# GpSimd takes over the factors and scales of the two attention quantisations

**Profiler page.** One profiled execution on the slowest core, in us unless ns is written; L12 is line 12 of the kernel. 1 busy time (PEld: TensorE's weight loads), 2 busy tenths in 40 slices (PEclk: granted clock), 3 DMA queues, 4 the chain that ended last, 5 costly groups with the idle time before them and its releaser, 6 DMA issues. The chain is left out here.

```text
span 1852.7 us, 38395 instructions
## 1 busy us (share of the span) xinstructions
PE 1607.2 (87%) x10466; PEld 936.1 (51%) x10466; DVE 1540.0 (83%) x3718; ACT 1342.0 (72%) x2701; POOL 982.8 (53%) x1678
## 2 busy tenths in 40 slices
PE   0489999999999999999999999999974888888887
PEld 0144455555455554445555445554432666666665
DVE  4378888888888888888888888888834999999997
ACT  2248877878777787787787787787674777767675
POOL 1335656666566656565656665665433444444443
PEclk9989999999999999999999999999996999999999
DMA  3223332333332333333333333233200010101011
GB/s 142 79 81 94 104 94 81 95 96 93 93 103 81 93 99 89 93 100 89 92 98 83 93 98 98 81 93 96 78 2 34 26 33 25 33 25 33 25 33 34
DMA packets 115014, 139.57 MB, mean 75 GB/s; under 512 B 8581, under 2 KB 101349, under 8 KB 114466
## 3 DMA queue, kind: packets, MB, share of 16 engines
q1 hardware_dynamic: 114978, 139.15, 26.9%
HBM read 68.81 MB, written 70.31 MB: 75 GB/s over the span
## 5 line engine op out<-in xcount | busy, mean ns | idle before, releaser
L717 DVE TENSOR_REDUCE maxima<-maxima_ps 125x1 f32<-125x375 f32 x1536 | 793.3, 541 | 111.4 <-PE maxima_ps L526 103.2
L592 ACT ACTIVATE probs<-scores_ps 125x750 f32<-125x750 f32 x768 | 589.8, 791 | 62.8 <-PE scores_ps L543 59.2
L526 PE MATMUL maxima_ps<-k_stack,q_stack 96*125 96x375 bf16 x1536 | 539.8, 357 | 80.4 <-DVE maxima L717 62.8
L526 PEld LDWEIGHTS maxima_ps<-k_stack,q_stack 96*125 96x125 bf16 x1536 | 207.8, 136 | 453.7 <-DVE maxima L717 342.2
L543 PE MATMUL scores_ps<-q_stack,k_stack 99*125 99x375 bf16 x1536 | 375.6, 326 | 2.0 <-ACT probs L592 1.7
L559 PE MATMUL heads_ps<-probs,values 125*32 125x375 f32 x3072 | 324.6, 495 | 0.0
L543 PEld LDWEIGHTS scores_ps<-q_stack,k_stack 99*125 99x125 bf16 x1536 | 209.4, 138 | 32.2 <-ACT probs L592 7.0
L1323 POOL TENSOR_SCALAR f_product_ints<-f_product,f_product_small 125x1024 f32<-125x1024 f32 x96 | 108.1, 1126 | 214.8 <-DVE f_product_small L1261 210.7
L1125 PE MATMUL gate_up_ps<-f_gu,f_x_ints_t 128*125 128x512 bf16 x768 | 183.6, 382 | 1.2 <-DVE f_product L1246 0.6
L1246 DVE SCALAR_TENSOR_TENSOR f_product<-gate_up_ps,f_gate_up_scale,f_silu 125x512 f32<-125x512 f32 x192 | 135.5, 745 | 18.8 <-ACT f_silu L1188 16.4
L1195 ACT ACTIVATE f_product_t<-turned_ps 128x1000 bf16<-128x1000 f32 x96 | 95.9, 999 | 54.6 <-PE turned_ps L1136 54.6
(11 more groups left out here) (131 smaller groups left out, 2645.9 us busy)
## 6 DMA issues: line engine op xcount, KB each, us to landing
q_stack<-q_scratch SPq DMA_DIRECT2D x64, 562.5 KB, 4.7
q_scratch<-parts SPq DMA_DIRECT2D x64, 281.2 KB, 3.2
k_stack<-k_scratch SPq DMA_DIRECT2D x64, 281.2 KB, 5.2
q_scratch<-parts SPq DMA_DIRECT2D x64, 187.5 KB, 3.8
out<-f_result SPq DMA_DIRECT2D x32, 375.0 KB
k_scratch<-parts SPq DMA_DIRECT2D x32, 281.2 KB, 3.1
x_sb<-x SPq DMA_DIRECT2D x32, 187.5 KB, 4.8
k_scratch<-parts SPq DMA_DIRECT2D x32, 187.5 KB, 3.8
```

What stands on the lines that cost most here:

```text
L526: nc.tensor.matmul(maxima_ps[0:P, u % 2, 0:T], q_stack[parity][0:ROWS, head, tile_cols(t)], k_stack[parity][0:ROWS, head // 2, :], start=T ...
L592: nc.scalar.activation(probs[:, n % TILES, 2 * k:2 * k + 2, :], scores_ps[0:P, k, :, 0:T], ACT.Exp, scale=float(D) ** -0.5).then_inc(probs ...
L717: nc.vector.tensor_reduce(maxima[:, t, head:head + 1], maxima_ps[0:P, u % 2, 0:T], axis=AX.X, op=ALU.max)\
```

**Timings so far.**

| | before |
|---|---|
| median of 3 runs | 1854.07 us |
| profiled execution, its time | 1854.88 us |
| its span in the trace | 1852.7 us |
| TensorE busy | 1607.2 us (87%) |
| VectorE busy | 1540.0 us (83%) |
| ScalarE busy | 1342.0 us (72%) |
| GpSimd busy | 982.8 us (53%) |
| largest group: VectorE's row maxima (L717), 1536 of 541 ns | 793.3 us busy, 111.4 us idle before them |

**Task.**

```python
def rmsnorm(x):
    return x * jax.lax.rsqrt(jnp.mean(jnp.square(x), axis=-1, keepdims=True) + EPS)
def act_quant(x):
    scale = 127.0 / jnp.clip(jnp.max(jnp.abs(x), axis=-1, keepdims=True), 1e-05, None)
    return jnp.clip(jnp.round(x * scale), -128, 127) / scale
def bitlinear(x, w, b):
    xn = rmsnorm(x)
    xq = xn + jax.lax.stop_gradient(act_quant(xn) - xn)
    wq = w + jax.lax.stop_gradient(weight_quant(w) - w)
    return xq @ wq.T + b
...
h = _L0_tok_ref(x, L0_tok_W, L0_tok_b)
h = h + _L0_attn_ref(_layernorm(h, axis=-1), ...)   # bitlinear: q, k, v, and the output
h = h + _L0_ffn_ref(_layernorm(h, axis=-1), ...)
```

**Patch.** VectorE takes the maximum of all three tiles in one instruction, at (7, 1) for the heads and at (8, 1) for the tokens, each followed by a reciprocal. Its factor and scale operations, at (8, 3) and (10, 1), are gone. GpSimd computes them in one chain (`factors`) between the gain and the quantisation, with one factor operation for each tile, and waits for the reciprocal before the power.

```diff
--- before.py
+++ after.py
@@ -357,7 +357,7 @@
         block = ctx.enter_context(nc.Block())
 
         H_STEPS, A_STEPS, SPLIT_STEPS, SHIFT_STEPS = 3, 5, 4, 5
-        SCALE_STEPS = 3
+        SCALE_STEPS, AMAX_STEPS = 3, 2
         SAVE_COUNT = 16 * len(Q_RUNS)
         tile_cols = lambda t: slice(P * t, P * (t + 1))
 
@@ -771,27 +771,12 @@
                         in1=tile, op0=ALU.mult, op1=ALU.add, accum_out=resid_sum[:, bass.ds(o * TILES + t, 1)])
                 last.then_inc(emptied[name], 1)
 
-            def largest(t, src, amax, inverse, done, b):
-
-                nc.vector.tensor_reduce(amax[:, t:t + 1], src[:, t, :], axis=AX.X, op=ALU.max,
+            def largest(src, amax, inverse, done, b):
+
+                nc.vector.tensor_reduce(amax[:, :], src[:, :, :], axis=AX.X, op=ALU.max,
                                         apply_absolute_value=True).then_inc(done, 1)
-                if t == TILES - 1:
-                    dve.wait_ge(done, b * (TILES + 1) + TILES)
-                    nc.vector.reciprocal(inverse, amax[:, :]).then_inc(done, 1)
-
-            def scale_factors(small, gain, amax, scales, weight_steps, done, b):
-
-
-
-                limit, top, inverse, factor = (small[:, small.shape[1] - 4 + i, :] for i in range(4))
-                nc.vector.scalar_tensor_tensor(out=factor, in0=inverse, scalar=127.0, in1=limit,
-                                               op0=ALU.mult, op1=ALU.min).then_inc(done, 1)
-                nc.vector.tensor_tensor(top, gain, amax[:, :], ALU.mult).then_inc(done, 1)
-                dve.wait_ge(done, b * SCALE_STEPS + 2)
-                n = weight_steps.shape[1]
-                nc.vector.scalar_tensor_tensor(
-                    out=scales, in0=top.unsqueeze(1).broadcast_to((P, n, TILES)), scalar=MIN_AMAX,
-                    in1=weight_steps.unsqueeze(2).broadcast_to((P, n, TILES)), op0=ALU.max, op1=ALU.mult).then_inc(done, 1)
+                dve.wait_ge(done, b * AMAX_STEPS + 1)
+                nc.vector.reciprocal(inverse, amax[:, :]).then_inc(done, 1)
 
             def slot(i, it):
                 name = NAME_AT.get(i)
@@ -813,28 +798,17 @@
                 nc.vector.scalar_tensor_tensor(out=attn[:, t, :], in0=attn[:, t, :], scalar=a_small[:, 1, t:t + 1],
                                                in1=vec("ln_b"), op0=ALU.mult, op1=ALU.add).then_inc(a_affine, 1)
 
-            def largest_head(t, o):
-                if t == 0:
-                    dve.wait_ge(a_affine, o * TILES + TILES)
-                largest(t, attn, u_amax, a_small[:, 6, :], u_amax_ready, o)
-
-            def largest_token(t, d):
-                dve.wait_ge(h_centred_ready, d * TILES + t + 1)
-                if t == 0 and (not isinstance(d, int) or d > 0):
+            def largest_heads(_, o):
+                dve.wait_ge(a_affine, o * TILES + TILES)
+                if not isinstance(o, int) or o > 0:
+                    dve.wait_ge(a_scaled, o * SCALE_STEPS)
+                largest(attn, u_amax, a_small[:, 6, :], u_amax_ready, o)
+
+            def largest_tokens(_, d):
+                dve.wait_ge(h_centred_ready, d * TILES + TILES)
+                if not isinstance(d, int) or d > 0:
                     dve.wait_ge(h_scaled, d * SCALE_STEPS)
-                largest(t, h_centred, h_amax, h_small[:, 4, :], h_amax_ready, d)
-
-            def head_factors(_, o):
-                dve.wait_ge(a_step, o * A_STEPS + A_STEPS)
-                dve.wait_ge(u_amax_ready, (o + 1) * (TILES + 1))
-                scale_factors(a_small, a_small[:, 3, :], u_amax, out_scale[:, :, :], w.step[0:P, WO:WO + 1], a_scaled, o)
-
-            def token_factors(_, d):
-                dve.wait_ge(h_step, d * H_STEPS + H_STEPS)
-                dve.wait_ge(h_amax_ready, (d + 1) * (TILES + 1))
-                if not isinstance(d, int) or d > 0:
-                    dve.wait_ge(emptied["qkv2"], d)
-                scale_factors(h_small, h_small[:, 1, :], h_amax, token_scale[:, :, :], w.unit_step[0:P, :], h_scaled, d)
+                largest(h_centred, h_amax, h_small[:, 4, :], h_amax_ready, d)
 
 
 
@@ -844,12 +818,8 @@
                 (5, 0): [(scale_heads, 0, OUTPUT)],
                 (5, 3): [(scale_heads, 2, OUTPUT)],
                 (6, 0): [(scale_heads, 1, OUTPUT)],
-                (7, 1): [(largest_head, 0, OUTPUT), (largest_head, 1, OUTPUT)],
-                (7, 3): [(largest_head, 2, OUTPUT), (largest_token, 1, EMBED)],
-                (8, 0): [(largest_token, 0, EMBED)],
-                (8, 3): [(head_factors, 0, OUTPUT)],
-                (10, 0): [(largest_token, 2, EMBED)],
-                (10, 1): [(token_factors, 0, EMBED)],
+                (7, 1): [(largest_heads, 0, OUTPUT)],
+                (8, 1): [(largest_tokens, 0, EMBED)],
             }
 
             def iteration(it, parity):
@@ -924,20 +894,38 @@
                 wait_alone(pool, split_step[i], step(3), passed)
                 tt(parts[:, i, 2, :], channels[:, i, :], parts[:, i, 1, :], ALU.subtract).then_inc(split_step[i], 1)
 
+            def factors(small, amax, amax_ready, steps, step_count, scaled, scales, weight_step, b, first, last_reader):
+
+                limit, top, inverse, factor = (small[:, small.shape[1] - 4 + i, :] for i in range(4))
+                gain = small[:, small.shape[1] - 5, :]
+                done = lambda k: b * step_count + first + k
+                wait_alone(pool, amax_ready, b * AMAX_STEPS + AMAX_STEPS, passed)
+                wait_alone(pool, steps, done(1), passed)
+                tt(gain, small[:, small.shape[1] - 6, :], half_power, ALU.pow).then_inc(steps, 1)
+                wait_alone(pool, steps, done(2), passed)
+                ts(limit, gain, MAX_FACTOR, 0.0, ALU.mult, ALU.add).then_inc(steps, 1)
+                tt(top, gain, amax[:, :], ALU.mult).then_inc(scaled, 1)
+                wait_alone(pool, steps, done(3), passed)
+                for t in range(TILES):
+                    last = ts(factor[:, t:t + 1], inverse[:, t:t + 1], 127.0, limit[:, t:t + 1], ALU.mult, ALU.min)
+                last.then_inc(scaled, 1)
+                wait_alone(pool, scaled, b * SCALE_STEPS + 1, passed)
+                if not isinstance(b, int) or b > 0:
+                    wait_alone(pool, last_reader, b, passed)
+                ts(scales, top, MIN_AMAX, weight_step, ALU.max, ALU.mult).then_inc(scaled, 1)
+
             def gain_of_tokens(c):
 
 
                 wait_alone(pool, h_squares_ready, c * TILES + TILES, passed)
                 ts(h_small[:, 0, :], h_squares[:, :], (1.0 + LN_EPS) / E, SPREAD * SPREAD * LN_EPS * LN_EPS, ALU.mult, ALU.add)\
                     .then_inc(h_step, 1)
-                pool.wait_ge(h_step, c * H_STEPS + 1)
-                tt(h_small[:, 1, :], h_small[:, 0, :], half_power, ALU.pow).then_inc(h_step, 1)
-                wait_alone(pool, h_step, c * H_STEPS + 2, passed)
-                ts(h_small[:, 2, :], h_small[:, 1, :], MAX_FACTOR, 0.0, ALU.mult, ALU.add).then_inc(h_step, 1)
+                factors(h_small, h_amax, h_amax_ready, h_step, H_STEPS, h_scaled, token_scale[:, 0, :], w.unit_step[0:P, :],
+                        c, 0, emptied["qkv2"])
 
             def quantise_tokens(c):
 
-                wait_alone(pool, h_scaled, c * SCALE_STEPS + 1, passed)
+                wait_alone(pool, h_scaled, c * SCALE_STEPS + 2, passed)
                 for t in range(TILES):
                     last = ts(h_centred[:, t, :], h_centred[:, t, :], h_small[:, 5, t:t + 1], MAGIC, ALU.mult, ALU.add)
                 last.then_inc(h_quantised, 1)
@@ -959,13 +947,11 @@
 
                 wait_alone(pool, u_squares_ready, o * TILES + TILES, passed)
                 ts(a_small[:, 2, :], u_squares[:, :], 1.0 / E, LN_EPS, ALU.mult, ALU.add).then_inc(a_step, 1)
-                pool.wait_ge(a_step, o * A_STEPS + 3)
-                tt(a_small[:, 3, :], a_small[:, 2, :], half_power, ALU.pow).then_inc(a_step, 1)
-                wait_alone(pool, a_step, o * A_STEPS + 4, passed)
-                ts(a_small[:, 4, :], a_small[:, 3, :], MAX_FACTOR, 0.0, ALU.mult, ALU.add).then_inc(a_step, 1)
+                factors(a_small, u_amax, u_amax_ready, a_step, A_STEPS, a_scaled, out_scale[:, 0, :], w.step[0:P, WO:WO + 1],
+                        o, 2, emptied["wo2"])
 
             def quantise_heads(o):
-                wait_alone(pool, a_scaled, o * SCALE_STEPS + 1, passed)
+                wait_alone(pool, a_scaled, o * SCALE_STEPS + 2, passed)
                 for t in range(TILES):
                     last = ts(attn[:, t, :], attn[:, t, :], a_small[:, 7, t:t + 1], MAGIC, ALU.mult, ALU.add)
                 last.then_inc(a_quantised, 1)
```

**Effect.** The edit cost 3.0% of the run time.

The changed kernel takes 1909.67 us (median of 4 runs, 1906.76 to 1917.01) against 1854.88 us before (4 runs): a ratio of 1.0296, with a 95% interval of 1.0273 to 1.0319. It is slower by some 55 us. The profiled execution took 1906.95 us, its span is 1904.8 us.

The account below looks back on a forecast made before the run. TensorE, feeding VectorE through two banks in fixed order, was taken to bound the attention stage; 0.2 to 0.8 us more a pass over 32 passes, about 6 to 26 us, taken as 13 us, gave 1867 us, range 1832 to 1886.

Parts of the forecast that it names:

- the new wait: TensorE's transposes of the quantised heads, free by 0.46 us before, would now wait, coming 0.4 us later than before.
- VectorE's saved work: Six VectorE operations removed per attention pass, about 0.8 us with gaps; behind the transposes only 0.1 to 0.3 us returns.
- its former wait of 0.79 us: The first removed VectorE operation, at (8, 3), waited 0.79 us for GpSimd's limit; the change removes that wait.
- the tokens' chain has room: In the attention stage, the tokens' chain was said to have room until the next pass.
- the sum: All terms in an attention pass: 0.2 to 0.8 us more, over 32 passes about 6 to 26 us, taken as 13 us.
- The chain: GpSimd's work before quantising the heads: some 1.3 us in place of 0.50 us, heads quantised 0.85 us later.
- The spare time of the transposes: TensorE's transposes of the quantised heads came 0.46 us after quantising was done, so were free by that much.
- The gain that VectorE's removed work was to bring behind the transposes: Behind the transposes VectorE does not hold TensorE, so work removed at step 10 gives back only 0.1 to 0.3 us.
- The delay by the undivided maximum: At (7, 1) the undivided maximum with reciprocal keeps the banks 0.5 us longer, delaying step 8's scores, the squares and GpSimd's chain.
- My own terms: Per pass: transposes 0.4 us later, banks kept 0.5 us longer, less 0.1 to 0.3 us given back.
- The rival: Transposes of the quantised heads don't bind; VectorE gains 1.2 us at step 8 every pass, 1816 us; faster by over 0.2%: 0.3.

**Why the prediction was wrong, though the direction was right.**

**The main cause.** The heads are quantised later, because GpSimd now forms their factors and scale in a chain between the power and the quantisation; TensorE reaches the transposes of the quantised heads 1.1 us earlier in the pass than before, waits there 2.26 us in every pass of the attention stage's loop, and holds everything behind them, VectorE's row maxima too. Between 200 and 1300 us these waits are 58.8 us, where before there were none. With four useless operations of that kind put into GpSimd's chain in the kernel before, and nothing else changed, the kernel went from 1853.84 to 1903.11 us, and a pass from 39.75 to 40.78 us. With the heads' factors back on VectorE the changed kernel took 1883.70 us, and a pass 40.12 us instead of 41.02 us. The 30 us that remain come with the undivided maximum of the heads: put into the kernel before by itself, it took that to 1886.72 us. Of these 30 us some 10 us are the 0.37 us in each of 26 passes, and 13 us are passes in which TensorE's granted clock fell to 0.50.

**What held.** That the new wait arises at this place, that VectorE's saved work and its former wait of 0.79 us are worth nothing behind it, and that the tokens' chain has room, all came out. A pass at full clock went from 39.75 to 41.02 us, and its growth of 1.27 us adds up from the traces: the chain is 1.25 us longer, the squares of the heads come 0.40 us later (4.56 us after the heads' maximum started instead of 4.16), and 0.32 us were to spare before; that is 1.33 us, by which the transposes do come later after the heads' maximum (9.37 us instead of 8.04), and 0.06 us of it is made up on the way to the next pass.

**The step that failed: the sum.** It counted 0.2 to 0.8 us in a pass, took 0.4 us of it, and 13 us in all; the pass gave 1.27 us and the attention stage 52.6 us. The pass makes some 28 of the 42.7 us by which 1867 us fell short: 0.87 us too little, 32 times. The rest was not in the sum: the passes at both ends of the stage, and the half clock.

- The chain was counted as 0.85 us longer and is 1.25 us longer. I priced each added operation at the 0.20 us of a small one with constants, which made 1.3 us with the waits in place of 0.50 us (0.80 us by these two figures, though 0.85 us stood in the sum). The three factor operations, on one column each and with a scalar read from memory, take 0.30 us each, and the scale 0.32 us. Putting the scale behind the quantisation gave back 0.23 us in a pass, as much as it took from the chain.
- The spare time of the transposes, put at 0.46 us, was too large by 0.14 us, which is what the transposes need after the quantisation ends even when they are waiting for it; 0.32 us were left.
- The gain that VectorE's removed work was to bring behind the transposes, put at 0.1 to 0.3 us, was about 0.03 us: from the transposes to VectorE's next forward scan 8.34 and 8.41 us in turn before, 8.31 and 8.39 us after.
- The delay by the undivided maximum was put at 0.5 us and measured 0.40 us. In the changed kernel, dividing the heads' maximum again took 0.34 us off a pass. Alone in the kernel before it costs 0.45 us, by another way: GpSimd's limit comes later, and VectorE's wait for it grew from 0.79 us to 1.31 us.
- The 12.6 us at the end of the stage were not counted. There the waits of TensorE for the quantised heads went from 11.6 us to 21.5 us, and the mean granted clock from 0.93 to 0.89; the same 905 matmuls kept it busy for 141.0 us instead of 134.9 us. Which part of the 12.6 us each of the two makes was not measured. The 5.6 us at the start were not counted either.
- My own terms (0.4 and 0.5 us, less 0.2) already gave 0.7 us, or 22 us over 32 passes; the 13 us taken are little more than half of it.

**The rival.** That VectorE would gain 1.2 us in every pass because the transposes would not wait: they waited in every pass. On VectorE, one maximum of three tiles takes 943 ns where three of one tile took about 405 ns each, partly overlapped; with the reciprocal they hold VectorE for 1.07 us instead of 1.19 us. The Trainium skill, in "VectorE: DVE Perf Modes", section on the TRN2 errata, says that a large tile pays a fixed cost once that small tiles pay each; the trace agrees, by 0.12 us of VectorE's time. That saving bought a later start of everything behind it.

**What stays open.** How often TensorE's clock falls after such a pause was not settled. In the 26 passes of the profiled execution it explains 1.3 us of the loss, and at the end of the stage an unknown part of 12.6 us; the other runs of the changed kernel, at mean clocks down to 0.967 instead of 0.972, took up to 10 us more.

**What to carry to other kernels.**

An engine that is half idle is still dear where its result is awaited: before moving work to it, find who waits for the end of its chain and how long that one could wait. Price small operations by rows of the same form (one column or three, a constant or a scalar from memory), not by any small operation of that engine. And where an engine follows a fixed order, a longer instruction in front of a shared bank delays all that is later in that order, even if it saves time in sum.

**What the runs showed of the hardware that was not expected.**

- On GpSimd an operation on 125x1 with a scalar operand from memory takes 0.30 us, longer than one on 125x3 with constants (0.20 us). It is the scalar and not the columns: on 125x3 with such a scalar the scale operation takes 0.32 us. On VectorE the factors of all three tiles took one operation of 0.16 us.
- Pauses of TensorE of 0.98 to 2.26 us were followed, in some passes and not in others, by stretches at a granted clock of 0.50, in which the eight matmuls of the heads took 1.48 us instead of 0.84 us; a pass then takes about 1.5 or 3.0 us longer. With the heads' maximum divided again, a pass at full clock became 0.34 us shorter, but the half clock came in 12 of 26 passes instead of 6 of the profiled runs, and 2.4 us were left of the gain between the medians, which is within the noise. The Trainium skill, in "TensorE: Matmul & The Clock Gate", section on the second failure mode (cycling through PSUM banks), says that brief idles between groups of matmuls can make the clock go to and fro between its two levels, while a matmul at full clock keeps its length. These traces agree: 0.84 us again in the passes at a clock of 1.00.
